# A front that convolves after the projection, a smaller and sooner early load, and the last two projections moved into the mix

### Which function is being tuned?

```python
proj = jnp.einsum('btd,od->bto', x, W_in)
gate = proj[..., :DI]
value_raw = proj[..., DI:2 * DI]
params = proj[..., 2 * DI:].reshape(Bsz, Tlen, H, 2)
xp = jnp.pad(value_raw, ((0, 0), (K - 1, 0), (0, 0)))
conv = dw_bias + sum((xp[:, k:k + Tlen, :] * dw_weight[:, k] for k in range(K)))
value = jax.nn.silu(conv)
dt = jnp.clip(jax.nn.softplus(params[..., 0] + dt_bias), DT_MIN, DT_MAX)
kd = K_MAX * jax.nn.sigmoid(params[..., 1])
A = jnp.exp(A_log)
bc = jnp.einsum('bti,oi->bto', value, W_bc).reshape(Bsz, Tlen, H, 4, N)
bc = bc / (jnp.sqrt(jnp.sum(bc * bc, axis=-1, keepdims=True)) + EPS)
...
z = S[..., None] * (z - dtE * A[None, :, :, None] * s + dtE * (Bz_t[..., None] * u_t[:, :, None, :]))
s = s + dtE * z + dtE * (Bx_t[..., None] * u_t[:, :, None, :])
y = jnp.einsum('bhn,bhnd->bhd', Cz_t, z) + jnp.einsum('bhn,bhnd->bhd', Cx_t, s)
```

### What was edited?

- The value is projected once per half; ScalarE multiplies it by the last tap and VectorE adds the other three, shifted (six instructions of 128 x 509 to 511), in place of four multiplications of weights (128 x 256) and of eight convolution matmuls. The taps are loaded as two rows of four per partition instead of a broadcast of all 1024 (128 x 1024 floats). The small loads go through ScalarE's queue, and the 4 MB of w_bc wait for them.
- Ahead of the first transposes there are 14 dummy matmuls instead of 9.
- The early load takes 96 tokens of pair 0 only, once block 5 is stored, and is issued before block 6's store; the rest is loaded after the last store (32 tokens of pair 0, all of pair 1).
- The projections of the last two pairs (14 and 15), instead of the last one, are issued in the mix: pair 14's before the first two transposes, as pair 15's was; pair 15's behind the first two scores.
- The sum of squares of pair 12 goes ahead of the first products; the lower-half copies stand at other places.

The diff, cut to its core (left out: renamed views and semaphores, the dropped padding, two reordered loops of copies):

```diff
-SOONER = P - STEPS
+SOONER = P - 2 * STEPS
...
-BEFORE_EXP = {0: 1, 2: 4, 3: 5, 4: 7, 5: 8, 6: 10, 7: 11}
-BEHIND_EXP = {0: 2, 1: 3, 3: 6, 5: 9}
+BEFORE_EXP = {0: 0, 1: 1, 2: 3, 3: 4, 4: 6, 5: 7, 6: 9, 7: 10}
+BEHIND_EXP = {1: 2, 3: 5, 5: 8, 7: 11}
 WARM = 9
-AHEAD = 1
+FIRST_WARM = 14
+AHEAD = 2
...
-    xn, dwb, wk, pick = cut(TILES, D), cut(DI, KC), cut(KC, DI), cut(LINKS, 2, P)
+    xn, conv, other, pick = cut(TILES, D), cut(2, T), cut(2 * T), cut(LINKS, 2, P)
...
-        sp.dma_start(alog[0:H, :], ins["A_log"]).then_inc(s["alog_loaded"], 16)
-        for t in range(TILES):
-            sp.dma_start(A[t * H:(t + 1) * H], ins["A_log"]).then_inc(s["A_loaded"], 16)
-        sp.dma_start(db[:], ins["db"]).then_inc(s["conv_loaded"], 16)
 
         sp.wait_ge(s["init"], 2)
         sp.dma_start(scratch["psi"][:, 0, :], entry(-1).rearrange("p r c n -> p (r c n)")).then_inc(s["id_stored"], 16)
+        for small in ("dtb_loaded", "A_loaded", "alog_loaded"):
+            sp.wait_ge(s[small], 16)
+        sp.wait_ge(s["conv_loaded"], 32)
...
-            if i == NBLK - 2:
-
                 for r in range(RINGX):
-                    sp.wait_ge(stored[r], 16 * len(range(r, NBLK - 1, RINGX)))
-                for n in range(2):
-                    load_tokens(sp, rec_ring(m), scratch["psi"], n, 0, SOONER, loaded[slot_of(n)])
-        sp.wait_ge(stored[(NBLK - 1) % RINGX], 16 * (len(range((NBLK - 1) % RINGX, NBLK, RINGX)) + len(LAST_PIECES) - 1))
+                    sp.wait_ge(stored[r], 16 * len(range(r, NBLK - 2, RINGX)))
+                sp.wait_ge(s["rec"], CHAIN * (SOONER + 1))
+                load_tokens(sp, rec_ring(m), scratch["psi"], 0, 0, SOONER, loaded[slot_of(0)])
+        for r in range(RINGX):
+            sp.wait_ge(stored[r], 16 * (len(range(r, NBLK, RINGX)) + (len(LAST_PIECES) - 1) * (r == (NBLK - 1) % RINGX)))
...
-        def tap_weights(tap):
-            dve.tensor_tensor(wk[:, tap], w_in[:, DI + PCOL:], dwb[:, :, tap], ALU.mult).then_inc(s["wk"], 1)
+        def add_tap(c, tap):
+
+            back = KC - 1 - tap
+            dve.wait_ge(s[f"tap{c}"], back)
+            dve.scalar_tensor_tensor(out=conv[:, c, back:], in0=CONV[c][:, 0:T - back], scalar=dw[:, c, tap:tap + 1],
+                                     in1=conv[:, c, back:], op0=ALU.mult, op1=ALU.add).then_inc(s[f"tap{c}"], 1)
...
         dve.wait_ge(s["exp2"], 2)
         dve.tensor_scalar(e2[:], e2[:], BIG, None, ALU.min).then_inc(s["capped"], 1)
-        tap_weights(1)
+        add_tap(0, 2)
         dve.wait_ge(s["ln2"], 2)
         dve.tensor_scalar(dt[:], e2[:, 0], DT_MIN, DT_MAX, ALU.max, ALU.min).then_inc(s["dt"], 1)
         dve.wait_ge(s["dt"], 1)
         dve.wait_ge(s["kd"], 1)
         dve.scalar_tensor_tensor(out=fm[:], in0=kd[:], scalar=K_MAX, in1=dt[:], op0=ALU.mult,
                                  op1=ALU.mult).then_inc(s["fm"], 1)
-        for tap in range(2, KC):
-            tap_weights(tap)
+        add_tap(0, 1)
+        add_tap(0, 0)
         dve.memset(low(-1)[:, 0], 0.0).then_inc(s["init"], 1)
         dve.memset(low(-1)[:, 1], 1.0).then_inc(s["init"], 1)
         for n in range(2):
             dve.wait_ge(s["exF"], n + 1)
             dve.tensor_tensor(ab[:, n], dt[:], ex[:, n], ALU.mult).then_inc(s["ab"], 1)
+        for tap in (2, 1, 0):
+            add_tap(1, tap)
         dve.reciprocal(rdt[:], dt[:]).then_inc(s["rdt"], 1)
...
-        def convolve(c, taps):
-            for tap in taps:
-                pe.wait_ge(s["wk"], tap + 1)
-                mm = pe.matmul(CONV[c][:], wk[:, tap, c * P:(c + 1) * P], xp[:, tap:tap + T], start=(tap == 0),
-                               stop=(tap == KC - 1))
-            if tap == KC - 1:
-                mm.then_inc(s["conv"], 1)
+        def project_value(c):
+            pe.matmul(CONV[c][:], w_in[:, DI + PCOL + c * P:DI + PCOL + (c + 1) * P], xp[:]).then_inc(s["raw"], 1)
 
         def project_gate(c):
-            pe.matmul(GATE[c][:], w_in[:, c * P:(c + 1) * P], xp[:, PAD:]).then_inc(s["gate_ready"], 1)
+            pe.matmul(GATE[c][:], w_in[:, c * P:(c + 1) * P], xp[:]).then_inc(s["gate_ready"], 1)
...
-        for _ in range(WARM):
+        for _ in range(FIRST_WARM):
...
         for c in range(2):
-            project_gate(c)
-        convolve(0, range(KC - 2))
+            project_value(c)
+        project_gate(0)
 
         pe.wait_ge(s["lf"], 1)
         pe.matmul(CUM[:, 0:P], ones_lt[:], lf[:]).then_inc(s["LF"], 1)
         pe.matmul(CUM[:, P:2 * P], ones_le[:], lf[:]).then_inc(s["LF"], 1)
-        convolve(0, range(KC - 2, KC - 1))
-        for n in range(3):
-            if n < 2:
-                pe.wait_ge(s["ab"], n + 1)
-            else:
-                pe.wait_ge(s["exF"], 3)
-                pe.wait_ge(s["abT_taken"], 1)
+        def turn_factor(n):
             pe.transpose(ABT[n][:, 0:P], ab[:, n] if n < 2 else ex[:, 2], k.ident[:]).then_inc(s["abT_ready"], 1)
-        convolve(0, range(KC - 1, KC))
-        convolve(1, range(KC))
+
+        def growth(g):
+
+            t, q = divmod(g, 2)
+            pe.matmul(DET[:], pfT[:, t * P:(t + 1) * P], flat[:, q * 512:(q + 1) * 512]).then_inc(s["g_ready"], 1)
+
+        for n in range(2):
+            pe.wait_ge(s["ab"], n + 1)
+            turn_factor(n)
+        project_gate(1)
+        pe.wait_ge(s["exF"], 3)
+        pe.wait_ge(s["abT_taken"], 1)
+        turn_factor(2)
         pe.wait_ge(s["pf"], 2)
...
+        pe.wait_ge(s["AB"], 1)
+        pe.wait_ge(s["pfT_taken"], 1)
+        growth(0)
...
+            if 0 < g < 2 * TILES:
+                pe.wait_ge(s["D"], g)
+                growth(g)
...
         act.dma_start(dtb[:], ins["dt_bias"].rearrange("(a h) -> a h", a=1).broadcast_to([P, H])).then_inc(s["dtb_loaded"], 16)
-        act.dma_start(dwb[:], ins["dw"].unsqueeze(0).broadcast_to([P, DI, KC])).then_inc(s["conv_loaded"], 16)
+        act.dma_start(A[:], ins["A_log"].unsqueeze(0).broadcast_to([TILES, H, N])).then_inc(s["A_loaded"], 16)
+        act.dma_start(alog[0:H, :], ins["A_log"]).then_inc(s["alog_loaded"], 16)
+        act.dma_start(dw[:], ins["dw"].rearrange("(c p) k -> p c k", p=P)).then_inc(s["conv_loaded"], 16)
+        act.dma_start(db[:], ins["db"]).then_inc(s["conv_loaded"], 16)
...
+        act.wait_ge(s["conv_loaded"], 32)
+        act.wait_ge(s["raw"], 1)
+        act.mul(conv[:, 0], CONV[0][:], dw[:, 0, KC - 1:KC]).then_inc(s["tap0"], 1)
...
+        act.wait_ge(s["raw"], 2)
+        act.mul(conv[:, 1], CONV[1][:], dw[:, 1, KC - 1:KC]).then_inc(s["tap1"], 1)
...
-        act.wait_ge(s["conv_loaded"], 32)
         for c in range(2):
-            act.wait_ge(s["conv"], c + 1)
-            act.activation(m["valueT"][:, c], CONV[c][:], ACT.Silu, bias=db[:, c:c + 1]).then_inc(s["value"], 1)
-            if c == 1:
+            if c == 0:
                 act.wait_ge(s["pfT_ready"], 1)
                 act.copy(pfT[:], PFT[0:PCOL, :]).then_inc(s["pfT_taken"], 1)
+            act.wait_ge(s[f"tap{c}"], 4)
+            act.activation(m["valueT"][:, c], conv[:, c], ACT.Silu, bias=db[:, c:c + 1]).then_inc(s["value"], 1)
+        for c in range(2):
             act.wait_ge(s["gate_ready"], c + 1)
             act.activation(m["gateT"][:, c], GATE[c][:], ACT.Silu).then_inc(s["gate"], 1)
-        store_low(act, 0)
...
-            if n == 2:
+            if n == 3:
 
                 sp.wait_ge(fs["phi"], 2)
             if n >= RL:
                 sp.wait_ge(s["prod"], 2 * (n - RL) + 2)
-            if n < 2:
+            if n == 0:
...
-            if p == 0:
-                fr["square"](act, PAIRS - 1)
+            if 0 <= p < AHEAD:
+                fr["square"](act, PAIRS - AHEAD + p)
...
         scale(0)
         scale(1)
         sums(SUMMED + 1)
+        sums(SUMMED + 2)
         done = 0
         for q in range(UNITS):
             products(q)
                     state(t, f)
                 evacuate(t, f)
                 done += 1
-            if q in (1, 3, 5, 8):
-                sums(WEIGHED + q // 2 - q // 8)
+            if q in (1, 3, 6):
+                sums(WEIGHED + 1 + q // 2 - q // 6)
```

More of the change, by code:

```diff
@@ L159, in front @@
 def front(k, m, ins, scratch, sb, sem, block):
-    PAD = KC - 1
     PCOL = 2 * H
@@ L171, in front @@
     db = sb("db", P, 2)
+    dw = sb("dw", P, 2, KC)
     skip = sb("skip", P, 2)
@@ L187, in front @@
     pfT = cut(T)[0:PCOL]
-    xp = cut(T + PAD)
+    xp = cut(T)
     w_in = cut(2 * DI + PCOL)
@@ L199, in front @@
     alphaA = m["bc"][:, HG * LINKS:].rearrange("p u (t n) -> p (u t) n", n=N)
-    sq = (dwb.rearrange("p o t -> p (o t)"), wk.rearrange("p t o -> p (t o)"))
+    sq = (conv.rearrange("p c t -> p (c t)"), other)
     half = xn.rearrange("p t (a n) -> p (t a) n", n=N // 2)
@@ L206, in front @@
         "mv", "vare", "std", "rstd", "xn", "xnT_ready", "xnT_taken", "dk_ready", "biased", "exp2", "capped", "ln2",
-        "dt", "kd", "fm", "lf", "LF", "exF", "ab", "abT_ready", "abT_taken", "aexp", "wk", "pf", "pfT_ready",
```

(39 more changed lines are left out.)

### What does the profiler show before the change?

One profiled execution on the slowest core, in us unless ns is written; L12 is line 12 of the kernel. 1 busy time (PEld: TensorE's weight loads), 2 busy tenths in 40 slices (PEclk: granted clock), 3 DMA queues, 4 the chain that ended last, 5 costly groups with the idle time before them and its releaser, 6 DMA issues.

```text
span 318.1 us, 5617 instructions; the slowest of 8 cores (310.8 to 318.1 us)
## 1 busy us (share of the span) xinstructions
PE 282.8 (89%) x1855; PEld 181.5 (57%) x1855; DVE 212.4 (67%) x672; ACT 175.0 (55%) x349; POOL 152.9 (48%) x218
## 2 busy tenths in 40 slices
PE   5499999999997579888688899999998999999994
PEld 4344334334443446566466678889644655577883
DVE  0379999999944998999999532202568877864200
ACT  1157667669662775555455544625765565643521
POOL 1239477878952577999899530000004444350000
PEclk9999999999999589999999999999999999999999
DMA  4791333313487837469995006600000000000000
GB/s 120 177 346 52 132 136 160 159 79 151 152 272 176 245 100 199 118 181 264 285 288 206 2 2 171 220 0 2 1 0 0 2 0 2 0 4 0 2 0 16
DMA packets 27119, 35.16 MB, mean 111 GB/s; under 512 B 2385, under 2 KB 22353, under 8 KB 25553
## 3 DMA queue, kind: packets, MB, share of 16 engines
q1 hardware_dynamic: 26802, 34.26, 34.6%
q10 hardware_dynamic: 288, 0.54, 0.4%
HBM read 26.20 MB, written 8.60 MB: 109 GB/s over the span
## 4 chain that ended last, share of the span: by engine, by line
PE 62%; DVE 9%; ACT 8%; DMA 7%; issue 7%; POOL 5%; POOLq 0%; ACTq 0%; DVEq 0%; SPq 0%
PE banks L1240 13%; PE banks L246 8%; PE banks L739 4%; PE banks L1442 4%; DMA psi<-ring 3%; PE banks L1214 3%; PE banks L1426 3%; DMA x<-in_x 3%; PE banks L469 2%; PE banks L757 2%; PE banks L413 2%; PE banks L1416 2%; ACT early L844 2%; PE banks L722 2%; PE banks L477 2%
## 5 line engine op out<-in xcount | busy, mean ns | idle before, releaser
L246 PE MATMUL banks<-wide,valueT 128*128 128x512 f32 x128 | 58.4, 599 | 0.2 <-ACT u L547 0.2
L1725 POOL TENSOR_SCALAR pr<-pr,rs,sg 128x512 f32<-128x512 f32 (+1 forms) x32 | 20.9, 664 | 72.3 <-DVE rs L1633 72.3
L960 DVE TENSOR_TENSOR det<-banks,ring 128x1024 f32<-128x1024 f32 x32 | 38.2, 1217 | 10.7 <-DMA ring<-psi 8.6
L246 PEld LDWEIGHTS banks<-wide,valueT 128*128 128x128 f32 x128 | 23.7, 190 | 33.2 <-issue 32.1
L392 DVE SCALAR_TENSOR_TENSOR banks<-ring,beta,banks 128x64 f32<-128x64 f32 x128 | 35.6, 278 | 0.0
L630 POOL TENSOR_TENSOR spare<-spare 128x512 f32<-128x512 f32 (+3 forms) x40 | 27.5, 688 | 13.6 <-ACT spare L271 11.2
L1069 POOL TENSOR_TENSOR det<-det 128x256 f32<-128x256 f32 x32 | 23.6, 737 | 17.0 <-DVE det L960 16.9
L389 DVE TENSOR_TENSOR banks<-banks,bc 128x64 f32<-128x64 f32 x128 | 29.1, 227 | 2.0 <-DVE ring L395 0.8
L722 PE MATMUL banks<-ident,det 128*128 128x128 f32 x64 | 13.9, 300 | 17.2 <-ACT early L844 10.8
L1240 PE MATMUL banks<-bc 128*128 128x256 f32 x128 | 28.6, 380 | 0.0
L844 ACT COPY early<-banks 128x512 f32<-128x512 f32 x32 | 19.0, 593 | 15.9 <-PE banks L725 15.8
(11 more groups left out here) (225 smaller groups left out, 578.0 us busy)
## 6 DMA issues: line engine op xcount, KB each, us to landing
ring<-psi SPq DMA_DIRECT2D x14, 768.0 KB, 6.0
psi<-ring SPq DMA_DIRECT2D x7, 1024.0 KB, 3.9
wide<-in_w_bc SPq DMA_DIRECT2D x4, 1024.0 KB, 11.8
bc<-in_f_h SPq DMA_DIRECT2D x2, 1024.0 KB, 9.1
wide<-in_f_h SPq DMA_DIRECT2D x2, 1024.0 KB, 8.1
ring<-psi SPq DMA_DIRECT2D x2, 672.0 KB, 9.0
psi<-ring SPq DMA_DIRECT2D x2, 512.0 KB, 10.8
bc<-in_wkv SPq DMA_DIRECT2D x1, 1024.0 KB, 9.2
```

What stands on the lines that cost most here:

```text
L246: mm = pe.matmul(k.bank[4 + g % 2 * 2 + u][:], m["valueT"][:, c, t * P:(t + 1) * P], w_bc[:, c, o:o + 4 * HN], start=(c == 0), stop=(c == 1))
L960: dve.tensor_tensor(pp[:, q % 2].rearrange("p (i b k c n) -> p i b k c n", b=2, k=2, c=2, n=N), sc.unsqueeze(4).broadcast_to([P, G4, 2, 2, ...
L1725: pool.tensor_scalar(row, row, rs[:, g % 2, sl, h:h + 1], sg[:, sl, hd:hd + 1], ALU.mult, ALU.mult).then_inc(s["scaled"], 1)
```

### How fast was the old version?

| | before |
|---|---|
| time, median of 3 runs | 319.52 us (319.34 to 324.83) |
| the profiled execution's own time | 319.77 us |
| its span (slowest core) | 318.1 us |
| spans of the 8 cores | 310.8 to 318.1 us |
| busy: PE / DVE / ACT / POOL | 282.8 / 212.4 / 175.0 / 152.9 us |
| shares of the chain that ended last | PE 62%, DVE 9%, ACT 8%, DMA 7%, issue 7%, POOL 5% |
| DVE's 128 steps, core 3 | from 22.64 to 83.7 us |
| first product of the mix (L960), core 3 | 100.07 us |
| first product of the mix, core 2 (span 310.8) | 95.59 us |
| DVE busy from 144 to 150 us | 5.86 of 6.00 us |

### What happened to the run time?

The kernel now needs 1.8% more time.

| | before | after |
|---|---|---|
| time, median | 320.37 us (4 runs, 319.34 to 324.83) | 326.69 us (4 runs, 325.89 to 340.96) |
| ratio, after to before | | 1.0177 (95%: 1.0134 to 1.0221) |
| span of the profiled execution | 318.1 us (core 3) | 324.2 us (core 1) |
| spans of the 8 cores | 310.8 to 318.1 us | 315.9 to 324.2 us |
| DVE's 128 steps end | 81.5 to 84.1 us | 79.0 to 85.7 us |

The kernel became slower by 1.8%, beyond its interval (whether by more than 2% is open), although the first product of the mix came sooner on every core, by 5.0 us on core 1 and by 13.0 us on core 3. On core 2 before, that product starts at 94.44 us, not at 95.59.

The account below looks back on a forecast made before the run. A chain was taken to bound the kernel: x, front, VectorE's 128 steps, last store, first load, VectorE-bound mix. The gain was put at 6 to 8.5 us: 319.5 - 7.5 = 312.0 us, range 307.5 to 316.5.

Parts of the forecast that it names:

- the second pair's transposes come about 6 us sooner: TensorE in the mix: the transposes of the second pair start about 6 us sooner than before the change.
- The square that waited 5.10 us for VectorE's sum no longer waits: ScalarE in the mix: a square's wait of 5.10 us for VectorE's sum, read in the kernel before, disappears.
- an earlier first product moves the end of the mix by about as much: Mix, VectorE busy 5.86 of 6 us: a sooner first product brings the mix's end about as much sooner.
- 3.4 us that return behind the first scores: TensorE: pair 15's four matmuls (3.4 us) leave the projections ahead of the mix and come back behind the first scores.
- The rival that I named: Taps of 1.2 us delay the steps 2 us; the relocated projection starves the second pair: 321 us; slower by over 2%: 0.04.
- The store and the load: Last piece's store and first load behind it: 4 us each, from 10.98 and 4.41; 7 us less.
- The first product: VectorE's first product of the mix: about 8 us sooner, near 92 us.
- TensorE allows less: Projections ran to 100.9 us, first transposes at 102.93; without pair 15's matmuls and starting some 2 us earlier, they end near 95.
- VectorE's busy share: In the mix VectorE is busy 5.86 of 6 us, taken as the sign that it bounds the mix.
- The front: Work ahead of VectorE's 128 steps: gains less the taps' cost, net, the steps start 0 to 1 us sooner.
- 1 to 1.5 us for x: Front: without the 0.5 MB broadcast beside x, which landed only after 8.30 us, 1 to 1.5 us less.
- 2 back for the taps: VectorE adds six taps for four weight products of 692 ns, three directly ahead of the steps: 2 us lost.

### Why was the prediction wrong?

I forecast 312.0 us (307.5 to 316.5) and 60% for a gain over 2%; the kernel went from 320.4 to 326.7 us.

**The main cause.** The change moved the projections of the last two pairs (14 and 15) between the first transposes and scores of the mix, and by that ScalarE's square of pair 14 behind the second pair's transposes, while VectorE's sum of that square stands already behind the fourth product. So VectorE waited 9.6 to 12.7 us at that sum on all eight cores, and the third pair of the mix came late: its transposes began at 118.64 us on the slowest core, against 113.13 before. With the sum alone moved two products later the kernel took 319.7 us; with the square alone moved ahead, 320.0 us, and the wait was 0.61 us. With pair 15's projection put back ahead of the first transposes, and with it pair 14's square ahead of the mix, it took 315.2 us: the two moved projections cost about 10 us, and the rest of the change was worth 4.3.

**The step that failed** is the forecast that the second pair's transposes come about 6 us sooner and the end of the mix with them. It rests on "The square that waited 5.10 us for VectorE's sum no longer waits", and on the sentence that an earlier first product moves the end of the mix by about as much. The first was true of the wait that I had read: the sum of pair 12 now stood ahead of the products. But I followed only that wait, and not where the moved squares and sums of pairs 14 and 15 came to stand in the programs of ScalarE and VectorE. The wait was turned round: before, ScalarE waited 5.10 us for VectorE; after, VectorE waited 12.08 us for ScalarE. The second pair's transposes came 0.8 us sooner on the slowest core, and the third pair's 5.5 us later. An engine that takes its instructions in order passes such a wait on to everything behind it. The Trainium skill, page "Perfetto Trace Analysis", section "Tensor Engine Instruction (MATMUL, LD_WEIGHTS)", calls the queues of ScalarE, VectorE and GpSimd strictly first in, first out; the trace agrees: the fifth product ran only after the sum (115.84 us, the sum at 113.51), though no load was under way from 108 to 118 us (that core's DMA share was 0.00), and with the sum moved behind it the fifth product ran at 101.43 us.

**The moved projection itself** I had counted as 3.4 us that return behind the first scores. It took 5.69 us on the slowest core: TensorE had stood idle three times just before (0.6, 0.8 and 1.7 us), and its granted clock from 100 to 108 us was 0.57, mostly 1.2 GHz. And it held GpSimd too, whose fifth combination waits for the end of that projection: 6.33 us in the run with the later sum. Putting the projection back took the time from 319.7 or 320.0 us, the two runs without the wait at that sum, to 315.2 us; by the ratios to the kernel before that is 3.5 to 4.4 us. Both of those runs still had a wait at a later sum (8.02 and 5.83 us), which went too, so that the share of the projection alone is not shown. The rival that I named, a relocated projection that starves the mix of its second pair, was thus right in part; I had priced it, with six slow taps, at 321 us and gave slower by over 2% a chance of 4%.

**The store and the load** were right: forecast 4 us each, measured 3.94 and 3.91 against 10.98 and 4.41 before. With the store no longer behind a load of 1.3 MB, the first product came 8.8 us after the end of the steps on the slowest core, where it had been 16.3.

**The first product**, forecast 8 us sooner and near 92 us, came 7.7 us sooner in the mean of the cores (97.4 to 89.7 us), but on the slowest core only 5.6 us sooner, at 94.5 us.

**That the first product's gain reaches the end** failed even where nothing stood between the mix's first matmuls. With the projection back ahead of the first transposes, TensorE went on all eight cores straight from its projections to the first transposes, 5.3 to 6.2 us after the first product. On the slowest core these transposes began at 99.69 us against 102.93 before, 3.2 us sooner, and from there to the end the cores took what they had taken (212.3 to 214.7 us; before, 211.9 to 215.8). So the first product no longer bound the kernel; the end of TensorE's projections did. The forecast had seen that TensorE allows less and moved the projections for it, but the move cost more than it gave. VectorE's busy share, from which I had argued, did not show this, and TensorE's, which I had given as 5.1 to 5.4 of 6 us in the mix, was 4.3 to 5.5 on the slowest core before, over five such stretches from 138 to 168 us.

**The front** was mis-sized on the cores that count. The named terms (1 to 1.5 us for x, 1 for fewer matmuls, 2 back for the taps) add up to 0 to 0.5 us, not to 1. x landed 4.5 to 6.6 us after its issue, in the mean of the cores 5.5 us, where it had been 6.0 to 8.3 us and 7.0 in the mean: 1.5 us less, the upper end of what I had counted. A tap cost VectorE 0.75 us, close to the 0.7 that I had taken. The steps began 1.4 us sooner in the mean. But the last core ended them at 85.7 us against 84.1 before. Its first projections ran at half clock (3.73 us for four records), but so they had before, 2.96 to 3.73 us over the eight cores. New is the half clock at the first projections of B and C: 3.78 us for four records, where before the change it was 1.98 on all eight cores. There the steps stood 3.1 us at the copy of their lower halves, which ScalarE makes behind those projections; before, that wait was 0.7 to 0.8 us on all cores. So the earliest core ended its steps 2.5 us sooner and the latest 1.6 us later.

What the clock cost can be read inside the run with the projection put back. Two of its cores had x at the same time (4.7 and 4.8 us) and the same rows until 20.4 us; the one whose clock fell there ended its steps 2.6 us and its span 2.5 us later, and six of eight cores fell. Why it fell is not shown. TensorE had less to do just before than in the kernel before, without the eight convolution matmuls: busy 4.8 to 5.7 of the 8 us from 16 to 24 us, where it had been 7.7. But the cores that kept the clock were busy no longer than those that fell (4.8 to 5.5 us against 5.6 to 5.7), and no run changed it alone. With eight more dummies six of eight cores kept the full clock there, and the time stayed at 316.1 us.

### What carries over to other kernels?

When an instruction is moved in one engine's order, look up every engine that waits for what it makes, and what stands between in the programs of all of them: here a square slid behind two transposes while its sum had been pulled ahead, and with the projection in the way it cost 10 us, more than twice what the rest of the change was worth. A chain that says "issue" for 14 us and an idle row whose releaser had ended 3 us before both ask for the same thing: read all engines' rows of that stretch in order of time. When two engines must both be ready for a stage, an earlier start of one gives only what the other allows: here the product came 6 us sooner and the transposes 3. And of a gain that a change brings to the mean core only what reaches the slowest counts.

### What did the runs show of the hardware?

- A store of 0.5 MB issued 2.0 us behind a load of 1.3 MB took 10.98 us to land; 9.3 us behind a load of 0.6 MB, 3.94 us (in both, stores of 0.5 MB or more stood between).
- TensorE's granted clock has two levels in these runs, 2.4 GHz (1.00) and 1.2 GHz, and it fell at places that differ from core to core within one execution: behind the dummies, four records of 128x512 took 1.94 us on some cores and up to 3.73 us on others. Over the changed kernel and the one with the projection put back, idle stretches of up to 0.45 us ahead of x's transposes went with 1.94 us, 0.5 to 0.8 us with 3.07 to 3.34 us, and 1.2 to 1.9 us with 3.60 to 3.73 us, save one core that kept the full clock after 1.6 us. With eight more dummies one core had only 0.23 us of idle there and took 3.29 us, so the idle stretch alone does not decide it. At the first projections of B and C the clock was down on 3, 6 and 2 of eight cores (the changed kernel, the projection put back, more dummies), some of which had kept it until then, and in the kernel before on none. The Trainium skill, page "TensorE: Matmul & The Clock Gate", section "What's actually happening", tells of a gate that grants half of the pulses to an array that was idle and all of them to a busy one; by that, more dummies would have mended the front, and the trace agrees for 7 of 8 cores there and not for the two that fell 10 us later, with matmuls in between.
